# ScalarE's order of exponentials and bank copies in a cross-attention kernel, and one copy moved to GpSimd

## What was changed

ScalarE's four exponentials of a unit can now be made in two halves. In the K_TRANSPOSED and TILES01 slots the bank is copied between the halves (before: ahead of all four). In the Q2 slot the order is now exponentials, bank copies, `max_rows` (before: bank copies, `max_rows`, exponentials). The PIP and TILE2 slots keep their order, and TILE2's second copy, into `oTlo`, is made on GpSimd from the first one; TensorE waits for it ahead of the output pieces.

```diff
@@ TensorE, output pieces
                     q = piece - OUT0
+                    pe.wait_ge(o_last, b + 1)
@@ ScalarE, bank_piece
                 elif piece == TILE2:
-                    copy(oThi[0:ROWS[2], 2, :], sharedP[0:ROWS[2], 0:S])
-                    copy(oTlo[0:ROWS[2], 2, :], sharedP[0:ROWS[2], 0:S]).then_inc(oT_done, 1)
+                    copy(oThi[0:ROWS[2], 2, :], sharedP[0:ROWS[2], 0:S]).then_inc(oT_done, 1)
@@ ScalarE, exponentials
+            def exp_half(b, u, q):
+                if not is_unit(b, u):
+                    return
+                sc = scoresP[u % 2][:, 0:2 * QB * T_ALL].rearrange("p (k t) -> p k t", t=T_ALL)
+                if q == 0:
+                    act.wait_ge(max_done, UNITS * b + u + 1)
+                    wait(act, yp_done, UNITS * (b - 1) + u + 1)
+                    if u == 0:
+                        wait(act, fused_done, b - 2)
+                    copy(heads_of(sip[b % 3], u),
+                         sc[:, :, T:T_ALL].rearrange("p (q h) n -> p q h n", q=QB))
+                for h in range(2):
+                    last = nc.scalar.activation(prob[:, u, 2 * q + h, :], sc[:, 2 * q + h, 0:T], ACT.Exp,
+                                                bias=nm[:, u // HALF, q, h, u % HALF:u % HALF + 1])
+                if q == QB - 1:
+                    last.then_inc(exp_done, 1)
             def exp_unit(b, u):
...
+                for q in range(QB):
+                    exp_half(b, u, q)
@@ ScalarE, the pass
-            BEFORE_EXP = (K_TRANSPOSED, PIP, TILE2, TILES01, Q2)
+            BEFORE_EXP, AMID_EXP = (PIP, TILE2), (K_TRANSPOSED, TILES01)
             for b in PASSES:
                 for s in range(UNITS):
                     piece, off = PIECES[s]
-                    if piece in BEFORE_EXP:
+                    if piece in AMID_EXP:
+                        exp_half(*unit(b, s + 1), 0)
                         bank_piece(piece, b + off)
-                    if s % HALF == HALF - 1:
-                        max_rows(b, s // HALF)
-                    exp_unit(*unit(b, s + 1))
-                    if s == 8:
-                        roots(b - 1)
-                    if piece not in BEFORE_EXP:
+                        exp_half(*unit(b, s + 1), 1)
+                    elif piece == Q2:
+                        exp_unit(*unit(b, s + 1))
                         bank_piece(piece, b + off)
+                        max_rows(b, 1)
+                    else:
+                        if piece in BEFORE_EXP:
+                            bank_piece(piece, b + off)
+                        if piece == PIP:
+                            max_rows(b, 0)
+                        exp_unit(*unit(b, s + 1))
+                        if s == 8:
+                            roots(b - 1)
+                        if piece not in BEFORE_EXP:
+                            bank_piece(piece, b + off)
                     exp_transposed(*unit(b, s - 6))
@@ GpSimd
+            def last_output(b):
+                if not is_batch(b):
+                    return
+                pool.wait_ge(oT_done, 2 * b + 1)
+                if b:
+                    pool.wait_ge(*mm_of(OUT1, b - 1))
+                g.tensor_copy(oTlo[0:ROWS[2], 2, :], oThi[0:ROWS[2], 2, :].bitcast(f32)).then_inc(o_last, 1)
...
                 vip_blocks(b - 1)
+                last_output(b - 2)
                 high_context(b + 2)
```

More of the change, by code:

```diff
@@ L204, in cross_attention @@
                                                  sem("vbd_ready"))
+        o_last = sem("o_last")
         q_sum, q_high = sem("q_sum"), sem("q_high")
@@ L659, in split_first_x, with exp_unit @@
                 copy(xhi[:], xT[0][:]).then_inc(x_high, 1)
-            def exp_unit(b, u):
+            def exp_half(b, u, q):
                 if not is_unit(b, u):
                     return
[L665 to L668, removed]
                 sc = scoresP[u % 2][:, 0:2 * QB * T_ALL].rearrange("p (k t) -> p k t", t=T_ALL)
[L670 to L675, removed]
+                if q == 0:
[10 more added lines that the diff above has]
+                    last.then_inc(exp_done, 1)
+            def exp_unit(b, u):
+                for q in range(QB):
+                    exp_half(b, u, q)
             def max_rows(b, g):
```

## What the kernel has to compute

```python
q, k_t, v_t = heads(x @ W_q), heads(text @ W_k), heads(text @ W_v)
probs_t  = softmax(q @ k_t.T * Dh ** -0.5)
text_out = probs_t @ v_t
qsem     = l2norm(probs_t @ text)
fused    = q @ k_ip.T * Dh ** -0.5 + 0.5 * (qsem @ l2norm(ip).T)
ip_out   = (softmax(fused) * spatial_mask) @ v_ip
out      = (text_out + ip_out) @ W_out + b_out + x
```

## Where the time went without the edit

| | before |
|---|---|
| time, median of 3 (lowest to highest) | 905.73 us (903.38 to 906.81) |
| profiled execution: its time, its span | 905.13 us, 903.4 us |
| TensorE busy | 867.0 us, 96% |
| VectorE busy | 744.9 us, 82% |
| ScalarE busy | 714.5 us, 79% |
| GpSimd busy | 532.2 us, 59% |
| chain of work that ended last | 92% TensorE, 3% ScalarE, 2% VectorE |
| mean granted TensorE clock | 0.986 |

### Profiler output for the unedited kernel

One profiled execution on the slowest core, in us unless ns is written; L12 is line 12 of the kernel. 1 busy time (PEld: TensorE's weight loads), 2 busy tenths in 40 slices (PEclk: granted clock), 3 DMA queues, 4 the chain that ended last, 5 costly groups with the idle time before them and its releaser, 6 DMA issues.

```text
span 903.4 us, 24664 instructions
## 1 busy us (share of the span) xinstructions
PE 867.0 (96%) x6634; PEld 835.9 (93%) x6634; DVE 744.9 (82%) x3878; ACT 714.5 (79%) x2637; POOL 532.2 (59%) x646
## 2 busy tenths in 40 slices
PE   5689999999999999999999999999999999999995
PEld 4588999999999999999999999999999999999984
DVE  4378788888888888888888888888888888889883
ACT  4578788888888888888888888888888888888851
POOL 7846557765555776555577655557765555775210
PEclk9999999999999999999999999999999999999995
DMA  7544454545445454544455444444545445544310
GB/s 275 143 134 132 104 136 127 140 133 138 125 121 140 128 143 134 133 129 123 130 143 136 135 130 132 123 132 139 139 134 132 129 125 132 138 110 107 95 51 29
DMA packets 71258, 116.50 MB, mean 129 GB/s; under 512 B 15360, under 2 KB 45520, under 8 KB 71120
## 3 DMA queue, kind: packets, MB, share of 16 engines
q1 hardware_dynamic: 70592, 114.75, 46.8%
q10 hardware_dynamic: 528, 0.17, 0.1%
HBM read 41.79 MB, written 10.81 MB: 58 GB/s over the span
## 4 chain that ended last, share of the span: by engine, by line
PE 92%; ACT 3%; DVE 2%; POOL 1%; issue 1%; DMA 1%; SPq 0%; POOLq 0%; ACTq 0%; DVEq 0%
PE yP L531 32%; PE sharedP L400 18%; PE stP L515 9%; PE scoresP L490 8%; PE sharedP L426 4%; PE sharedP L461 4%; PE sharedP L444 4%; PE sharedP L446 3%; PE sharedP L467 2%; PE sharedP L448 2%; PE sharedP L430 2%; PE stP L502 2%; PE sharedP L436 1%; ACT prob L673 1%; PE sharedP L453 1%
## 5 line engine op out<-in xcount | busy, mean ns | idle before, releaser
L673 ACT ACTIVATE prob<-scoresP,nm 128x116 f32<-128x116 f32 x1280 | 353.8, 370 | 0.0
L531 PE MATMUL yP<-rhs,probT 116*128 116x138 f32 x2560 | 353.7, 280 | 0.0
L531 PEld LDWEIGHTS yP<-rhs,probT 116*128 116x128 f32 x2560 | 323.8, 189 | 1.7 <-issue 0.3
L859 DVE SCALAR_TENSOR_TENSOR yp<-yP,prob 128x116 f32<-128x116 f32 x1280 | 277.0, 271 | 28.2 <-PE yP L531 27.8
L826 DVE TENSOR_REDUCE nm<-scoresP 128x4 f32<-128x464 f32 x320 | 202.6, 634 | 51.0 <-PE scoresP L490 50.9
L689 ACT ACTIVATE probT<-stP 116x512 f32<-116x512 f32 x320 | 193.4, 604 | 16.0 <-PE stP L515 16.0
L490 PE MATMUL scoresP<-ks,qs 96*128 96x240 f32 x640 | 135.4, 293 | 7.2 <-ACT prob L673 7.2
L515 PE MATMUL stP<-qs,ks 100*116 100x256 f32 x640 | 138.3, 297 | 0.8 <-ACT probT L689 0.7
L1100 POOL TENSOR_TENSOR clo<-cT,cvhi 128x464 fp32r<-128x464 f32 x32 | 37.8, 1181 | 133.2 <-DVE fsh L941 133.0
L490 PEld LDWEIGHTS scoresP<-ks,qs 96*128 96x128 f32 x640 | 101.3, 191 | 9.6 <-ACT prob L673 5.6
L859 DVE DVE_READ_ACCUMULATOR yp<-yP,prob 128x1 f32 x1280 | 103.8, 81 | 0.0
(11 more groups left out here) (141 smaller groups left out, 1817.6 us busy)
## 6 DMA issues: line engine op xcount, KB each, us to landing
xT<-in_xt SPq DMA_DIRECT2D x32, 384.0 KB, 3.3
qs<-qhi SPq DMA_DIRECT2D x128, 96.0 KB, 2.1
ks<-kdhi SPq DMA_DIRECT2D x128, 90.0 KB, 2.1
xn_both<-in_x SPq DMA_DIRECT2D x32, 320.0 KB, 3.2
out_y<-y_both SPq DMA_DIRECT2D x32, 320.0 KB, 2.6
qs<-qhi SPq DMA_DIRECT2D x128, 64.0 KB, 2.0
cT<-in_ctxt SPq DMA_DIRECT2D x32, 240.0 KB, 3.8
ks<-kdhi SPq DMA_DIRECT2D x128, 60.0 KB, 2.0
```

What stands on the lines that cost most here:

```text
L531: last = mm(yP[u % 2][:, q, h * YW:(h + 1) * YW], probT[:, u % 2, h, q * P:(q + 1) * P], rhs[b % 2][:, PAIR_AT[u], h * ZW:h * ZW + YW], st ...
L673: last = nc.scalar.activation(prob[:, u, k, :], sc[:, k, 0:T], ACT.Exp, bias=nm[:, u // HALF, k // 2, k % 2, u % HALF:u % HALF + 1])
L859: last = v.scalar_tensor_tensor(yp[:, 2 * q + h, :], yP[u % 2][:, q, at:at + T], 1.0, prob[:, u, 2 * q + h, :], ALU.mult, ALU.mult, accum_ ...
```

## Forecast, written ahead of the run

The prediction took TensorE to bound the kernel. It summed 30 passes with Q2 copies at 0.6 us each, about 18 us, less a little where ScalarE runs ahead, to 921 us, range 903 to 935.

## Measured

Run time went up by 2.3%.

| | before | changed |
|---|---|---|
| time, median of 6 runs (lowest to highest) | 904.66 us (902.28 to 906.81) | 925.41 us (923.8 to 926.87) |
| profiled execution: span, mean granted TensorE clock | 903.4 us, 0.986 | 922.9 us, 0.987 |
| one pass, K_ROWS to K_ROWS | 26.35 us | 27.06 us |

The ratio is 1.0228, 95% interval 1.0207 to 1.025. The clock is the same, so the 20.75 us are not a matter of clock. They are 0.67 us for each of 31 passes.

What follows compares the result with a forecast made beforehand.

Steps and rivals of the forecast that it cites:

- The bound by TensorE: Whole kernel: TensorE is busy 96% of the span and 92% of the chain; filling ScalarE's idle time shortens nothing by itself.
- The Q2 slot: Exponentials first make the copies later, so TensorE stalls ahead of its transposed scores: about 0.65 us a pass, summed as 0.6.
- The K_TRANSPOSED slot: Bank copies ahead of OUT1 end near 432.0, by itself 0.6 us; behind TensorE's new stall, almost nothing is added.
- Less a little where ScalarE now runs ahead: In the sum: a small gain of unstated size, taken off the about 18 us of Q2 loss.
- TILES01 and GpSimd's copy: TILES01 is copied about when it was; the copy on GpSimd saves ScalarE some 0.25 us a pass off the chain.
- The way to the other side: VectorE's earlier maxima let exponentials fit ScalarE's 1.05 us idle ahead of Q2; 0.1 us waits vanish: 902 us, no separate chance.

## Review

### Why the prediction was right, and where a term was too small

**The main cause.** The change puts the four exponentials ahead of two things that TensorE needs in the Q2 slot: the bank copies and, behind them, the copy of the row maxima into `nmT`. The exponentials wait for VectorE's maxima, which in the kernel before ended at 451.0 us, while the Q2 copies could start at 451.45; those 0.45 us are too little for exponentials of 1.1 us. There was no slack behind them either: in the kernel before `nmT` was written at 452.58 us and TensorE went on at 452.63. TensorE has nothing left to do until `nmT` is written, and waits. The changed kernel's profile has 22.0 us of such waits in 31 passes, and it took 925.4 us where the kernel before took 904.7. Three runs show that this is the cause. With `nmT` copied straight after the exponentials and the K_TRANSPOSED slot put back, that wait fell from 22.1 to 1.9 us and the time from 922.3 us (that slot alone put back) to 910.9 us. With the maxima taken about 0.45 us earlier on VectorE and the K_TRANSPOSED slot put back, the wait fell from 22.1 to 7.6 us and the time from 922.3 to 909.4 us. With the Q2 and K_TRANSPOSED slots both put back it took 903.8 us, as before.

**ScalarE works in order.** The trace of the changed kernel shows `nmT` copied at 462.01 us, although the transposes that it reads ended near 461.0 us (the last one is listed at 460.75 with 0.27 us): the exponentials and the two Q2 copies stood ahead of it. The Trainium skill says in "Perfetto Trace Analysis", section "Tensor Engine Instruction (MATMUL, LD_WEIGHTS)", that ScalarE and VectorE execute strictly in the order of their queues; this trace agrees. The Q2 copies too stood ready behind the exponentials: their last matmul ended at 460.57 us (460.29 and 0.28), and the first copy started at 461.24.

**The bound by TensorE: right.** The prediction took TensorE, with 92% of the chain, as the bound, and ScalarE's idle time as time that costs nothing. With only the TILES01 split and GpSimd's copy left in, ScalarE was busy 5.6 us less (708.9 against 714.5 us) and the time did not move (ratio 0.9996, interval 0.9982 to 1.001). The Trainium skill warns in "Perfetto Trace Analysis", section "Identifying the Most-Contended Engine", that the busy share of matmuls is no good measure of how close TensorE is to roofline, its peak rate, and puts the share of weight loads and the share of the peak arithmetic in its place. Here the trace agrees: in the slower kernel matmul busy time rose from 867.0 to 874.2 us for the same 6634 matmuls, and its share fell only from 96% to 95%, while weight loads kept their 835.9 us (now 835.7) and fell from 93% to 91% of the span.

**The Q2 slot, predicted at 0.65 us and summed as 0.6: right.** The stretch from OUT0 to K_ROWS grew by 0.62 us a pass, and with the K_TRANSPOSED slot put back alone the loss was 18.1 us, where the sum had 18. That they meet within 0.1 us is partly luck: the 0.65 us worked out for a pass, times the 31 waits in the trace, would be 20 us, and the sum had 30 times 0.6.

**The K_TRANSPOSED slot, "I add almost nothing": the reason was right, the size too small.** The reason was that VectorE sets the late maximum there and does not move with TensorE's new stall, so that stall hides this one. The traces show it: VectorE takes 7.0 us from its work on OUT0 to this maximum in the kernel before, in the changed kernel, and with the Q2 slot alone put back. In that last run the stall came out in the open: the kernel took 923.9 us, and TensorE's weight loads waited 19.8 us ahead of OUT1. So a split that costs 19.7 us alone cost only 3.1 us on top of the other. But that is not nothing: ahead of OUT1 0.16 us a pass were left. The stall by itself had been put at 0.6 us, about what the Q2 slot's 0.62 us hide; it measured 19.8 us in 28 waits, 0.7 us each. The forecast end of the bank copies, 432.0 us, comes out if they are taken to end where the next ScalarE instruction starts; in the changed trace the last of them ends 0.11 us after that (467.62 against 467.51 us), and OUT1 starts behind its end (467.68). This term is most of the distance from the 921 us forecast to the 925.4 measured.

**"Less a little where ScalarE now runs ahead": not seen.** The sum took some 3 us off for this (905.7 and 18 are 923.7 us, and it forecast 921). With only the TILES01 split and GpSimd's copy left in, ScalarE had 5.6 us less to do and the kernel took 903.8 us against 904.2: no gain clear of the noise.

**TILES01 and GpSimd's copy, predicted off the chain: right for the two together.** They left the time where it was, 903.8 against 904.2 us in the same comparison. That one gains what the other costs was not tested, but the waits in that run speak against it: no wait of TensorE for GpSimd's copy is listed there, and its wait ahead of VG, behind the TILES01 copy, is 5.5 us over the kernel where it was 5.7.

**The way to the other side did not come about.** It had VectorE, relieved by the stalls, take the maxima so early that the exponentials fit into ScalarE's idle time. VectorE took them no earlier: they start 1.03 us behind the start of its work on OUT0 (458.50 to 459.53), before 1.04 (449.33 to 450.37). From their end, at 460.16 us, the exponentials and the Q2 copies ran without a gap to the copy of the maxima at 462.01. When an edit did take them 0.45 us earlier, 5 us of loss were still left. TensorE's small waits stayed too: the one ahead of VG on VectorE's copy was 5.7 us over the kernel before and is 5.8 now.

### What to carry to other kernels

When an engine off the bound is idle because it waits for the bound engine, making it less busy gains nothing by itself (here 5.6 us less on ScalarE, and the same time). Work put into that gap loses time if its input comes late and what stands behind it is what the bound engine waits for. So compare two times before reordering such a queue: when the input of the inserted work is ready, plus its duration, against the moment at which the bound engine will want the copy behind it; here 451.0 + 1.1 us against copies that could start at 451.45. Two such delays in one pass need not add: where both follow the same third engine, removing one lets the other come out, so both have to be undone to see either (putting one back gained 1.5 or 3.1 of 20.75 us, both gained all).
